# The last output store of a scan and expert block on 8 cores, issued in two halves

## The edit

The store of the last chunk becomes two DMAs of 1 MB each. The first takes output blocks 0 to 3 and waits for the fourth addition, the second takes blocks 4 to 7 and waits for the eighth. The stores of the other chunks are as they were. In `emitY2grp` and `emitOuts` the choice of the PSUM bank is written with a variable `bi` that has the same value as before, and a flag `y2_final` is recorded that nothing reads.

```diff
@@ emitY2grp
-                    pb = ps_kv if d % 4 < 2 else ps_a
-                    tensor.matmul(pb[:, d % 2, :], b2_bf[:, d * 128:(d + 1) * 128],
+                    pb, bi = (ps_kv if d % 4 < 2 else ps_a), d % 2
+                    tensor.matmul(pb[:, bi, :], b2_bf[:, d * 128:(d + 1) * 128],
                                   g_bf[:], start=True, stop=False)
...
+            K["y2_final"] = next_c is None
+
@@ emitOuts
-                    pb = ps_kv if d % 4 < 2 else ps_a
-                    ii = vector.tensor_tensor(x2buf(c)[:, d, :], pb[:, d % 2, :],
+                    pb, bi = (ps_kv if d % 4 < 2 else ps_a), d % 2
+                    ii = vector.tensor_tensor(x2buf(c)[:, d, :], pb[:, bi, :],
                                               x2buf(c)[:, d, :], ALU.add)
@@ emitStore
             tsl = slice(c * TC, (c + 1) * TC)
+
+            if c == NCH - 1:
+                def _st(sync):
+                    sync.wait_ge(s_dve.h, K["out"][3])
+                    sync.dma_start(out=outT_v[:, 0:4, tsl],
+                                   in_=x2buf(c)[:, 0:4, :]).then_inc(s_st.h, 16)
+                    sync.wait_ge(s_dve.h, K["out"][E - 1])
+                    sync.dma_start(out=outT_v[:, 4:8, tsl],
+                                   in_=x2buf(c)[:, 4:8, :]).then_inc(s_st.h, 16)
+                on("sync", _st)
+                s_st.n += 32
+                rec(K, "st", s_st)
+                return
```

More of the change, by code:

```diff
@@ L824, in _y2 @@
                         tensor.wait_ge(s_dve.h, K["out"][d - 4])
-                    pb = ps_kv if d % 4 < 2 else ps_a
-                    tensor.matmul(pb[:, d % 2, :], b2_bf[:, d * 128:(d + 1) * 128],
+                    pb, bi = (ps_kv if d % 4 < 2 else ps_a), d % 2
+                    tensor.matmul(pb[:, bi, :], b2_bf[:, d * 128:(d + 1) * 128],
                                   g_bf[:], start=True, stop=False)
                     for e in range(E):
-                        ii = tensor.matmul(pb[:, d % 2, :],
+                        ii = tensor.matmul(pb[:, bi, :],
                                            w2_bf[:, e, d * 128:(d + 1) * 128],
```

## The computation

```python
# x: (8, 2048, 1024) float32; one sequence of 2048 x 1024 for each core
def attn(x, w_qkva, gamma):                  # x is layer-normed before
    h = rmsnorm(x, gamma)
    q, kv, a = split(einsum('bnd,ed->bne', h, w_qkva), 3)
    a = sigmoid(a)
    y = scan(y[t] = a[t] * y[t-1] + kv[t])   # along the sequence
    return q * y

def ffn(x, W1, b1, W2, b2, Wg, bg):          # x is layer-normed before; 8 experts, H = 128
    gate = softmax(einsum('bsd,de->bse', x, Wg) + bg)
    h = relu(einsum('bsd,edh->bseh', x, W1) + b1)
    y = einsum('bseh,eho->bseo', h, W2) + b2
    return einsum('bse,bseo->bso', gate, y)

x = x + attn(layernorm(x))
x = x + ffn(layernorm(x))
```

## Where the time went without the edit

| | before |
|---|---|
| time, median of 2 runs | 519.25 us (518.82 to 519.68) |
| the profiled execution: its time | 517.68 us |
| the profiled execution: span of the slowest core | 516.1 us |
| spans of the eight cores | 501.3 to 516.1 us |
| PE (TensorE matmul) busy | 402.8 us, 78% of the span |
| DVE (VectorE) busy | 236.7 us, 46% |
| ACT (ScalarE) busy | 114.0 us, 22% |
| POOL (GpSimd) busy | 102.1 us, 20% |
| outT<-x_sb, the stores | 4 issues of 2048 KB, median 6.5 us from issue to landing |

### Profiler output for the unedited kernel

How to read it: one execution, slowest core, us unless ns; L and a number is a source line. 1 busy time by engine, 2 the same in 40 slices (tenths; PEclk the granted TensorE clock), 3 DMA queues, 4 the chain that set the end, 5 groups by cost and what they waited for, 6 DMA issues and landing times.

```text
span 516.1 us, 4738 instructions; the slowest of 8 cores (501.3 to 516.1 us)
## 1 busy us (share of the span) xinstructions
PE 402.8 (78%) x1510; PEld 149.4 (29%) x1540; DVE 236.7 (46%) x356; ACT 114.0 (22%) x179; POOL 102.1 (20%) x76
## 2 busy tenths in 40 slices
PE   0424499834688999849979999768989998898894
PEld 0101144301122444213323444223323442233231
DVE  0265333442655443347476344448455343673221
ACT  0220001450015101710213112610232106302200
POOL 6000002401900022305500013219000123140000
PEclk9955789985597999889998999989979999998888
DMA  7999996082000000380300000630400000004004
GB/s 118 214 167 157 163 155 108 0 201 45 0 0 2 0 1 1 90 155 1 132 31 1 1 0 2 182 62 1 163 0 2 0 1 1 1 0 164 1 0 163
DMA packets 18231, 32.06 MB, mean 62 GB/s; under 512 B 656, under 2 KB 4752, under 8 KB 18208
## 3 DMA queue, kind: packets, MB, share of 16 engines
q0 software_dynamic: 9584, 14.98, 19.1%
q1 hardware_dynamic: 8624, 16.79, 10.1%
HBM read 38.35 MB, written 8.39 MB: 91 GB/s over the span
## 4 chain that ended last, share of the span: by engine, by line
PE 58%; DMA 18%; DVE 13%; issue 4%; ACT 2%; another core or an unknown queue 2%; POOL 1%; DVEq 0%; ACTq 0%; POOLq 0%
PE ps_kv L415 11%; PE ps_a L434 10%; PE ps_q L483 10%; DMA xbf<-xT 10%; DMA wq_bf<-wqT 8%; PE ps_kv L724 8%; PE ps_a L829 5%; PE ps_a L724 3%; DVE rows L235 3%; PE ps_kv L829 2%; PE ps_q L288 2%; DVE y_sb L589 2%; DVE hbf L592 2%; PE ps_a L627 1%
## 5 line engine op out<-in xcount | busy, mean ns | idle before, releaser
L506 POOL TENSOR_TENSOR x_sb<-x_sb,y_sb 128x512 f32<-128x512 f32 x32 | 40.5, 1266 | 269.5 <-DVE y_sb L494 269.4
L415 PE MATMUL ps_kv<-hbf,wq_bf 128*128 128x512 bf16 x248 | 66.9, 395 | 17.8 <-DVE hbf L876 7.7
L434 PE MATMUL ps_a<-hbf,wq_bf 128*128 128x512 bf16 x252 | 61.8, 387 | 5.4 <-DVE wq_bf L199 5.3
L457 DVE TENSOR_TENSOR_SCAN y_sb<-asig,carry,ps_kv 128x512 f32<-128x512 f32 x24 | 30.7, 1280 | 62.6 <-ACT asig L446 62.6
L483 PE MATMUL ps_q<-hbf,wq_bf 128*128 128x512 bf16 x252 | 58.8, 379 | 0.2
L446 ACT ACTIVATE asig<-ps_a 128x512 f32<-128x512 f32 x32 | 19.1, 597 | 158.3 <-PE ps_a L434 153.7
L724 PE MATMUL ps_kv<-hbf,w_bf 128*128 128x512 bf16 x186 | 47.9, 405 | 0.5 <-issue 0.2
L288 PE MATMUL ps_q<-xbf,statc 128*1 128x512 bf16 x32 | 14.0, 610 | 37.6 <-DMA xbf<-xT 37.6
L415 PEld LDWEIGHTS ps_kv<-hbf,wq_bf 128*128 128x128 bf16 x256 | 25.5, 100 | 55.9 <-issue 31.0
L434 PEld LDWEIGHTS ps_a<-hbf,wq_bf 128*128 128x128 bf16 x256 | 25.1, 99 | 36.6 <-issue 7.9
L483 PEld LDWEIGHTS ps_q<-hbf,wq_bf 128*128 128x128 bf16 x256 | 25.1, 98 | 30.2 <-issue 0.6
(11 more groups left out here) (82 smaller groups left out, 396.2 us busy)
## 6 DMA issues: line engine op xcount, KB each, us to landing
x_sb<-xT SPq DMA_DIRECT2D x4, 2048.0 KB, 14.4
outT<-x_sb SPq DMA_DIRECT2D x4, 2048.0 KB, 6.5
wq_bf<-wqT POOLq DMA_DIRECT2D x3, 2048.0 KB, 41.6
xbf<-xT POOLq DMA_DIRECT2D x3, 1024.0 KB, 17.1
w_bf<-w1p POOLq DMA_DIRECT2D x1, 2048.0 KB, 66.8
w_bf<-w2p POOLq DMA_DIRECT2D x1, 2048.0 KB, 78.3
xbf<-xT POOLq DMA_DIRECT2D x2, 512.0 KB, 13.0
wg_bf<-wgp POOLq DMA_DIRECT2D x1, 256.0 KB, 78.5
```

Of the source, the lines that this page charges most:

```text
L415: ii = tensor.matmul(ps_kv[:, j % 2, :], wq_bf[:, k, (8 + j) * 128:(9 + j) * 128], hbf[:, k, :], start=(k == 0), stop=(k == KC - 1))
L434: ii = tensor.matmul(ps_a[:, j % 2, :], wq_bf[:, k, (16 + j) * 128:(17 + j) * 128], hbf[:, k, :], start=(k == 0), stop=(k == KC - 1))
L457: s_dve.inc(vector.tensor_tensor_scan(y_sb[:, j, :], asig[:, j % 2, :], ps_kv[:, j % 2, :], init, ALU.mult, ALU.add))
L506: ii = gpsimd.tensor_tensor(x2buf(c)[:, j, :], x_sb[:, j, :], y_sb[:, j, :], ALU.add)
```

## A guess before measuring

The prediction took the last store's 6.5 us, serial after the eighth addition on every core, as setting the end; 519.25 - 2.7 = 516.55 us, predicted as 516.6 us, between 514.8 and 518.6 us.

## Timing with the edit

Run time went down by 0.67%.

| | before | after |
|---|---|---|
| time, median (42 and 43 runs) | 520.39 us | 517.18 us |
| ratio after to before | | 0.9933, 95% interval 0.9915 to 0.9951 |
| the profiled execution: its time | 517.68 us | 516.04 us |
| the profiled execution: span of the slowest core | 516.1 us (core 0) | 514.5 us (core 4) |
| end of the eighth addition to end of that span | 6.9 us | 4.3 us |

The change makes the kernel faster by 0.7%: (1 - 0.9933) x 520.39 us = 3.5 us, with an interval from 2.5 to 4.4 us. Against a threshold of 2% that counts as no change.

The account below looks back on a forecast made before the run.

Parts of the forecast that it names:

- 2.7 us off: Tail after the eighth addition: half the bytes takes 2.7 us instead of 5.4 us, so 2.7 us are gone.
- 1.1 us for start and completion: Last store: of 6.5 us from issue to landing, some 1.1 us does not go with the bytes.
- a last landing of 3.8 us: Second half of the last store: lands about 3.8 us after its issue, where the whole store took 6.5 us.
- the first half meets nothing: First half, issued at 500.6 us, lands near 504.4 us, almost 5 us before the second is issued; DMA engines idle.
- The way to the slower side: Second store takes the full 6.5 us, first slows W2 reads by some 1 us: 520.3 us; no own chance given.
- the starting time: Time of the kernel before, 519.25 us, from which the prediction subtracted its 2.7 us.
- two runs of it can differ by half a per cent: Whole kernel before: its runs can differ by as much as the predicted gain, half a per cent.

Follow-up runs that it names:

- the store alone: Two-part store of the last chunk put into the kernel before, without the rewritten bank indices and unused flag: 514.20 us, ratio 0.9943 (0.9915 to 0.997).

## Afterwards

### Why the prediction was right

**The main cause.** The last store used to move 2 MB after the last addition, with every engine idle; now it moves 1 MB then, and the other 1 MB has moved beside the last four W2 groups. On the slowest core the final wait for the store falls from 6.2 to 3.6 us, and the stretch from the eighth addition to the end from 6.9 to 4.3 us. On the other seven cores the stretch shrinks as much, from 6.9 or 7.0 to between 4.3 and 4.5 us. It is the early start that does it and not the splitting: with both halves held back until the eighth addition the kernel took 517.26 us, against 517.39 us for the kernel before beside it (ratio 0.9996), and with the first half sent after the fourth addition, 514.20 us (ratio 0.9943). These two kernels differ by 3.1 us, and they differ in the addition that the first half waits for, and in nothing else.

**The size of the step.** The prediction took 2.7 us off: 5.4 us of DMA busy time for 2 MB, halved, and 1.1 us for start and completion, so a last landing of 3.8 us. It was 4.0 us, and 2.6 us went from the tail. The bytes took what was forecast (in the changed kernel the DMA engines are busy 0.38 of 7 us, 2.7 us, for the second half); the part beside them was 1.3 us and not 1.1 us. The landings measured at four sizes, on the slowest core of each execution, are these:

| bytes in the last store | issue to landing | end of the eighth addition to end of span |
|---|---|---|
| 2 MB (kernel before) | 6.5 us | 6.9 us |
| 1 MB (changed kernel) | 4.0 us | 4.3 us |
| 512 KB (three parts) | 2.7 us | 3.0 us |
| 256 KB (eight parts) | 2.4 us | 2.75 us |

The DMA engines were idle when the first three of these were issued; of the eight parts, the one ahead was about 0.3 us from landing. From 2 MB down to 512 KB the landings lie on a line of 1.5 us and 2.5 us for each MB: the first two sizes give the line, and the third, 2.75 us by it, measured 2.7 us. The DMA engines' busy share gave 2.7 us for each MB, and so left too little for the fixed part. The Trainium skill's page DMA: Bandwidth & Descriptors, section Anatomy of one DMA — SWDGE (gpsimd) path, gives a fit for DMAs issued from GpSimd, of 2.0 us and the bytes at 436 GB/s; an estimate by it is 6.8, 4.4, 3.2 and 2.6 us for these four. The traces here, of DMAs issued from SyncE, are 0.2 to 0.5 us below it, and from 512 to 256 KB they fall by 0.3 us where the fit would fall by 0.6 us.

**No harm to the work beside it.** The prediction said that the first half meets nothing. It landed 4.2 us after its issue at 501.64 us, so at 505.8 us, more than 4 us before the second was issued at 510.24 us. The fourth and the eighth addition start 8.60 us apart in both kernels. The way to the slower side, that a half-size DMA takes the full 6.5 us and slows the matmuls, did not occur in either part: the second half landed after 4.0 us, and the last groups of matmuls kept their 2.15 us each on all cores.

**The whole and its uncertainty.** 516.6 us was predicted and 517.18 us measured, against a kernel before that measured 520.39 us instead of 519.25 us in its longer series. That the two times agree to 0.6 us is partly luck: the starting time was 1.1 us too low, which makes the prediction low, and the step taken from it was smaller than the one measured, which makes it high. The same kernel before took 517.39 us in another series, so its own time moves from series to series by as much as the step. It was also said that two runs of it can differ by half a per cent; the runs known then differed by 0.2% (0.4% with the profiled one), and the longer series bears it out. Taken as a difference, 2.7 us were predicted and 3.5 us (2.5 to 4.4) measured. The 2.6 us of the tail lie inside that interval, near its lower end. With the store alone the gain was 2.9 us (1.6 to 4.4), and there the mean span of all eight cores fell by 2.7 us (standard error 0.3 us) beside 2.5 us in the tail. That the 0.9 us between 2.6 and 3.5 us are only the scatter of runs was not shown; no run points to another cause, the run with the store alone leaves little room for one, and DVE, ACT and POOL have the same busy times before and after.

### What to carry to other kernels

Where a kernel ends with one large store, count what it moves after the last instruction that makes its data; that part is serial on every core, and everything before it can be sent as soon as it is ready, if the DMA engines are idle. The gain is the difference of two landing times (here 6.5 and 4.0 us), so it can be read off before trying and is bounded by the store's whole landing; it is small beside a long kernel, and a comparison of many runs is needed to see it. The same split without an earlier start brought nothing (517.26 us against 517.39 us).

Halves were not the best split here. In three parts, the last of 512 KB, the tail fell to 3.0 us and the ratio was 0.9932; in eight parts of 256 KB, each sent after its own addition, the tail fell to 2.75 us and the ratio was 0.9912 (512.47 us). The intervals of the ratios for two, three and eight parts overlap, so it is the tails that rank them.

### What the runs showed of the hardware

The landing time of a store was 6.5, 4.0, 2.7 and 2.4 us for 2 MB, 1 MB, 512 KB and 256 KB. Each halving down to 512 KB saved 2.5 to 2.6 us for each MB taken away; that from 512 to 256 KB saved 0.3 us, half of what this rate would give. Smaller stores were not tried.

Two stores of 1 MB issued one right behind the other are done almost when one of 2 MB would be: the first after 4.0 us, as if it were alone, and the second 6.1 us after its own issue, and so at most 0.2 us later than a single 2 MB store issued with the first.

The cores of one execution end far apart although they run the same program: spans of 502.5 to 514.5 us in the changed kernel, with a mean granted clock from 0.874 on the longest to 0.895 on the two shortest. This spread of 12 us is over three times the 3.5 us that the change brings, and which core is the slowest changes from run to run (core 0 before, core 4 after). What makes the cores differ was not looked into. So single spans cannot be compared from trace to trace; the distances inside the tail can.
